# Decoder layer on eight cores: decay sums as split fp32r products, the first norm as stages, and new order tables

## The chip, the cores and the metric

The kernel runs on one Trainium2 chip, on all 8 cores, one batch element to each; the cores do not exchange data. A core has TensorE (PE, with its weight loads PEld), VectorE (DVE), ScalarE (ACT), GpSimd (POOL) and SyncE (SP), which issues the DMAs here. The metric is device time in microseconds of the slowest core.

## The reference, cut to what matters

`x` has 256 rows of 512 for each batch element. Three sublayers follow one another, each with a residual sum and a layer norm:

```python
x = _layernorm(x + _L0_attn_ref(x, ...))        # gated delta rule
x = _layernorm(x + _L0_xattn_ref(x, ctx_512, ...))  # latent cross attention
x = _layernorm(x + _L0_ffn_ref(x, ...))         # ternary feed forward

# inside the first: a causal convolution and silu on q, k, v, then per head and row
g = -jnp.exp(A_log) * jax.nn.softplus(hidden_states @ W_a + dt_bias)
S = S * jnp.exp(gt)[..., None, None]
v_adj = (vt - jnp.einsum('bhk,bhkv->bhv', kt, S)) * bt[..., None]
S = S + kt[..., None] * v_adj[..., None, :]
o = jnp.einsum('bhk,bhkv->bhv', qt, S)
```

The recurrence is done in two chunks of 128 rows. Within a chunk the factor between rows i and t is the exponential of a sum of `g` over the rows between them: these are the decay sums.

## The kernel before, in words

The program is `layer1`, `layer2` and `layer3`, one block each with five instruction streams. An engine runs its stream in order and waits on semaphores; a wait holds up all that is behind it on that engine.

**Layer 1** (`layer1`, from line 292) works in four groups `f` of four value heads and two key heads. For a group, `pj` projects eight tiles (two k, four v, two q) with fp32 split into a high and a low fp32r part: three products for each of four slices (`project`, line 546), half a tile a stage. ScalarE makes the high part of a weight tile (`split`), GpSimd the low part. ScalarE scales a projected tile by the convolution's last tap (`tap`), VectorE adds the other three (`conv`, line 1029 on), and `silu` follows. Then comes the front of a group: `pre` forms the masked gates, `kv` turns k and v, `decay` makes the decay sums on TensorE (line 596) and their exponentials on ScalarE, `krs`, `knorm` and `kht` norm and turn k, `kk` makes the products of keys with keys and queries. `jac` inverts the 16-row diagonal blocks in 15 steps, each a set of small products on TensorE and one addition on VectorE (`tc`, line 1071). `expand`, `turn`, and three levels `lev_y` and `lev_t` join the blocks to an inverse of 128 rows (`tt`). The back of a group is `solve0`, `solve1`, `solve2` for each of the two chunks, `state`, `ksqs`, `outs`, `onorm`, `ot`, `ot_gate`, `proj_out` and `acc`; `z` are the output gate's tiles. `busy` is a product whose result nobody reads (line 802). `context` and `context_keys` make keys and values for layer 2. The order of all of it is a table of words, `LAYER_1` (line 221): `run` (line 396) goes through it on every engine and calls the stage's function where that engine has one. So the table sets each engine's order, and through it who waits for what.

Decay sums before, lines 604 to 608: a product that writes the mask `never16` into a bank, then for each of four heads an fp32 product of `after` with the head's masked gates `bg`:

```python
for h in range(HG):
    ins = pe.matmul(bk[:, h * P:(h + 1) * P], after, bg[:, c, h, :],
                    start=False, stop=True, skip_group_check=True)
```

`bg` comes from GpSimd (`pre`, line 1185), two products of 128x512 a group, one for each chunk `c`.

Behind the table, as plain code, TensorE turns the normed rows for layer 2 (line 812 on), with nine products to pass the time; ScalarE and VectorE split them into `xh` and `xl`. Statistics and norm of the last `acc` stand in that stage on VectorE (line 1145 on), the root on GpSimd.

SyncE's loads of layer 1 are written in sequence (line 444 on). `load_o` and `load_z` wait until their single buffer is free, `load_qkv` for the group before the last.

**Layer 2** (`layer2`) works in eight pairs of heads `u` by a table `LAYER_2` (line 267): `A` queries from `x`, `B` three parts into the latent space, `rope` on VectorE and GpSimd, `C` to 64 dimensions, `D` scores, maxima and exponentials, `scale` (`pr`), `E` transposes, `F` context, `G` output. `split_q`, `split_k`, `split_o` split weights; `sign` turns feed-forward weights to their signs on ScalarE, from stages that DMAs fill. Its loads are issued by a loop over slots (line 1345 on). **Layer 3** is the feed forward and is not touched.

## Time and profile before

| | us |
|---|---|
| median of 3 runs (409.05 to 410.13) | 409.92 |
| the profiled execution, whole | 408.38 |
| its span on the slowest core, first to last instruction | 406.6 |
| TensorE busy | 372.2 |
| VectorE busy | 232.8 |
| ScalarE busy | 235.5 |
| GpSimd busy | 247.2 |

Times in the rows below count from the first instruction of core 3, the slowest. Layer 1 ends near 239 us, layer 2 near 370 us. A timeline row gives start, length, engine, line, what is written from what, and in brackets the engine's idle time before it with what ended it. A busy TensorE is not one at its peak: the ends of its products are modelled, and starts tell its pace.

### The profile page before, as it was taken

The page shows a single profiled execution, that of the slowest core. Times are in us where ns is not written, and L with a number is a line of the kernel's source. Part 1 is how long each engine was busy: PE and PEld are TensorE (multiplying, and loading weights), DVE is VectorE, ACT ScalarE, POOL GpSimd, SP SyncE. Part 2 cuts the span into 40 slices and gives each one's busy share as a digit, 9 for nine tenths or more (in the row PEclk, how much of TensorE's full clock was granted, in tenths as well). Part 3 has the DMA queues.
Part 4 walks back from the last instruction along what each step waited for, and adds up shares of the span by engine and source line. Part 5 has one row for each costly group of instructions (what it writes and reads, how often), then busy time and mean ns, then how long its engine had stood idle before and what let it go on. Part 6 is the DMA issues. An engine that isn't in the chain of part 4 may idle for free. (4 is left out here: it accounts for less than half of the span.)

```text
span 406.6 us, 7885 instructions; the slowest of 8 cores (402.5 to 406.6 us)
## 1 busy us (share of the span) xinstructions
PE 372.2 (92%) x3065; PEld 300.5 (74%) x3065; DVE 232.8 (57%) x466; ACT 235.5 (58%) x496; POOL 247.2 (61%) x215
## 2 busy tenths in 40 slices
PE   5789889999999999999999987799999999888993
PEld 3779678998689886985578556578887887556882
DVE  1565883587745877264543455537855686454634
ACT  3588547844677436755335325658867767436650
POOL 0377599578966599759605504847869853342332
PEclk9699999999999999999999989969999999999998
DMA  8999042000067000570024149987796762000001
GB/s 160 330 295 268 19 141 72 35 2 2 2 189 214 2 2 2 186 204 0 3 102 157 53 102 246 280 284 180 239 257 183 199 161 99 0 2 1 2 1 52
DMA packets 11701, 48.04 MB, mean 118 GB/s; under 512 B 1296, under 2 KB 1808, under 8 KB 9872
## 3 DMA queue, kind: packets, MB, share of 16 engines
q1 hardware_dynamic: 11664, 47.54, 39.8%
q8 instruction: 24, 0.39, 0.4%
q14 instruction: 13, 0.11, 0.1%
HBM read 47.01 MB, written 0.52 MB: 117 GB/s over the span
## 5 line engine op out<-in xcount | busy, mean ns | idle before, releaser
L1183 POOL TENSOR_TENSOR w_low<-wp,w_high 128x512 fp32r<-128x512 f32 x31 | 39.4, 1282 | 29.1 <-ACT w_high L867 29.0
L1676 POOL TENSOR_TENSOR rot<-rot 128x1024 f32<-128x1024 f32 (+1 forms) x16 | 29.5, 1847 | 37.0 <-DVE rot L1591 37.0
L556 PE MATMUL bank<-xh,w_high 128*128 128x256 f32 x192 | 42.6, 318 | 6.9 <-ACT w_high L867 3.0
L556 PE MATMUL bank<-xl,w_high 128*128 128x256 f32 x192 | 36.9, 288 | 0.0
L556 PE MATMUL bank<-xh,w_low 128*128 128x256 f32 x192 | 36.8, 287 | 0.0
L556 PEld LDWEIGHTS bank<-xh,w_high 128*128 128x128 f32 x192 | 29.7, 199 | 8.0 <-issue 5.4
L798 PE MATMUL bank<-wo,at 128*128 128x512 f32 x64 | 33.7, 621 | 0.0
L556 PEld LDWEIGHTS bank<-xh,w_low 128*128 128x128 f32 x192 | 29.6, 197 | 0.0
L556 PEld LDWEIGHTS bank<-xl,w_high 128*128 128x128 f32 x192 | 29.6, 197 | 0.0
L1035 DVE SCALAR_TENSOR_TENSOR yv<-bank,pack,yv 128x255 f32<-128x255 f32 (+2 forms) x48 | 22.7, 477 | 5.5 <-ACT yv L876 4.6
L651 PEld LDWEIGHTS bank<-tc,mneg 128*128 128x128 f16 x448 | 16.5, 96 | 12.4 <-DVE tc L1071 7.1
L1613 DVE TENSOR_TENSOR ll<-bank,lT 128x512 fp32r<-128x512 f32 x8 | 5.5, 692 | 34.1 <-ACT lT L1553 34.1
L867 ACT ACTIVATE w_high<-wp 128x512 fp32r<-128x512 f32 x32 | 19.1, 624 | 8.9 <-PE bank L556 4.8
L1071 DVE TENSOR_TENSOR tc<-bank,pack 128x128 f16<-128x128 f32 x56 | 16.1, 287 | 14.3 <-PE bank L651 13.8
L651 PE MATMUL bank<-tc,mneg 128*128 128x16 f16 x448 | 19.9, 170 | 3.0 <-DVE tc L1071 3.0
L1794 POOL TENSOR_TENSOR pl<-pf,ph 128x512 fp32r<-128x512 f32 (+1 forms) x8 | 9.9, 1238 | 20.9 <-ACT ph L1785 20.9
L1591 DVE TENSOR_TENSOR rot<-bank,sinq 128x512 f32<-128x512 f32 (+1 forms) x32 | 21.9, 685 | 0.5
L1240 POOL TENSOR_TENSOR v<-v,tk 128x512 f32<-128x512 f32 x4 | 5.1, 1286 | 26.1 <-DVE r L1131 26.1
L1183 POOL TENSOR_TENSOR w_low<-wz,w_high 128x512 fp32r<-128x512 f32 x16 | 20.3, 1288 | 0.0
L1394 PE MATMUL bank<-xh,w_high 128*128 128x256 f32 x64 | 18.7, 292 | 1.6 <-PEq L423 1.6
L876 ACT ACTIVATE yv<-bank,pack 128x256 f32<-128x256 f32 x16 | 7.6, 472 | 21.0 <-PE bank L556 21.0
L1589 DVE TENSOR_TENSOR rot<-bank,cosq 128x512 f32<-128x512 f32 x24 | 16.4, 684 | 5.1 <-PE bank L1428 4.1
(284 smaller groups left out, 1131.6 us busy)
## 6 DMA issues: line engine op xcount, KB each, us to landing
wp<-in_W_qkv SPq DMA_DIRECT2D x8, 512.0 KB, 12.1
wp<-in_W_qkv SPq DMA_DIRECT2D x4, 1024.0 KB, 13.2
wz<-in_W_z SPq DMA_DIRECT2D x4, 1024.0 KB, 9.4
wo<-in_W_out SPq DMA_DIRECT2D x4, 1024.0 KB, 10.1
wkq<-in_w_kc_q SPq DMA_DIRECT2D x4, 768.0 KB, 10.2
wkv<-in_WgT SPq DMA_DIRECT2D x6, 512.0 KB, 6.9
...
```

Source lines behind the costliest of these rows:

```text
L556: ins = pe.matmul(bank, w[:, k, :], x[:, k, :], start=(k == 0 and part == 0), stop=(k == DC - 1 and part == 2))
L651: ins = pe.matmul(FC[:, u * BLK:(u + 1) * BLK], mneg[0][:, u // HG, u % HG, :], unit16[:, u, :] if n == 0 else tc[:, u, :], start=not last ...
L798: ins = pe.matmul((Y, Z)[c], onT[q][:, c, h, :], wo[:, h, :], start=(h == 0), stop=(h == HG - 1))
L867: act.activation(wh[n % RING], raw_tile(n), ACT.Copy).then_inc(a_wh, 1)
L1035: dve.scalar_tensor_tensor(y[:, back:T], B[6 + c % 2][:, 0:T - back], cw[:, f, c, 3 - back:4 - back], y[:, back:T], ALU.mult, ALU.add).the ...
L1071: dve.tensor_tensor(tc, FC[:, 0:2 * HG * BLK].rearrange("p (h t) -> p h t", t=BLK), unit16, ALU.add).then_inc(d_j, 1)
L1183: pool.tensor_tensor(wl[n % RING], raw_tile(n), wh[n % RING].bitcast(F32), ALU.subtract).then_inc(g_wl, 1)
L1394: ins = pe.matmul(bA[:, h * T:(h + 1) * T], w[:, h, k, :], x[:, k, :], start=(k == 0 and s == 0), stop=(k == DC - 1 and s == 2))
L1589: dve.tensor_tensor(rot[:, j], src, over(cosq, whole), ALU.mult).then_inc(d_B, 1)
L1591: dve.tensor_tensor(rot2[partners, (1, 0, 2)[j]], src[rows], over(sinq, rows), ALU.mult).then_inc(d_B, 1)
L1676: pool.tensor_tensor(rot[:, tiles], rot[:, tiles], rot2[:, tiles], ALU.add).then_inc(g_rope, 1)
L1794: pool.tensor_tensor(pl[n % 2][:, tiles], pf[n % 2][:, tiles], ph[n % 2][:, tiles].bitcast(F32), ALU.subtract).then_inc(g_pl, 1)
```

## The change

- **Decay sums.** The gates are split once into a high fp32r part (`gate_high`) and a low one (`gate_low`), and `after` is copied to fp32r (`after_r`), three more steps of VectorE in `gate.2`. GpSimd now forms `bgh` from the high part in place of `bg`; VectorE forms `bgl` from the low part in a `pre` of its own. `decay` does two fp32r products of 512 columns, all four heads at once, in place of four fp32 ones of 128, and waits for `d_bg` too.
- **The first layer's norm as stages.** `apply`, `xturn`, `seed` and `warm` are words of the table. `warm` writes bank 7, and the transposes go to banks 2 to 5 instead of 0 to 3.
- **Tables.** `LAYER_1` and `LAYER_2` have the same work in a new order: seven of the 20 fillers `busy` of layer 1 stand ahead of the Jacobi chain, the other 13 within it or behind it; all 12 of layer 2 stand ahead of the first `E`, where six did. Layer 2's loads are a table too, `LOADS_2`. In layer 1's loads, `pack16`, `load_z(0)`, the context's loads and `load_o` change place; `load_o(2)` and `load_o(3)` come ahead of the first query weights.

```diff
...
-pj.1.2.0 split.11 silu.1.0 conv.1.1.1 pj.1.2.1 jac.0.0 busy.0.0 conv.1.1.2 jac.0.1 busy.0.1 conv.1.1.3 jac.0.2 busy.0.2 conv.1.2.1 jac.0.3 busy.0.3 at.0
+conv.1.0.3 decay.0.1 kht.0 pj.1.1.1 kk.0 pj.1.2.0 pj.1.2.1 conv.1.1.1 split.10 jac.0.0 conv.1.1.2 jac.0.1 conv.1.1.3
+busy.0.7 tap.1.1 busy.0.8 tap.1.2 jac.0.2 conv.1.2.1 busy.0.9 split.11 split.12 conv.1.2.2 pj.1.3.0 jac.0.3 pj.1.3.1
...
-A.0 B.0.0 sign.0.0 rope.0.0 sign.0.1 B.0.1 rope.0.1 sign.0.2 B.0.2 rope.0.2 A.1 split_q.2 B.1.0 split_k.2 C.0
-sign.1.0 rope.1.0 sign.1.1 B.1.1 rope.1.1 sign.1.2 D.0 busy.0.0 busy.0.1 B.1.2 busy.0.2 busy.0.3 rope.1.2 scale.0 A.2 busy.0.4 busy.0.5 split_q.3 split_o.0 E.0 busy.0.6 busy.0.7 B.2.0 busy.0.8 busy.0.9 F.0 busy.0.10 busy.0.11
...
+A.0 rope.0.0 sign.0.0 rope.0.1 sign.0.1 rope.0.2 B.0.0 B.0.1 split_q.2 A.1 B.0.2 sign.0.2 C.0 B.1.0 split_k.2
+rope.1.0 D.0 sign.1.0 busy.0.0 rope.1.1 rope.1.2 scale.0 B.1.1 busy.0.1 B.1.2 A.2 busy.0.2 busy.0.3 split_o.0
...
+LOADS_2 = """
+rope_table.0 rope_table.1 wr.0 wq.2 wk.1 wo.0 sign.3 wq.3 sign.4 wr.1 sign.5 wq.4 sign.6 wk.2 wo.2 wq.5 sign.7
...
+        gate_low = g1.rearrange("p t h -> p (t h)")
...
-        bg, dec, m = (sb(name, [P, 2, HG, P]) for name in ("bg", "dec", "m"))
+        bgh, bgl = (sb(name, [P, 2, HG, P], F32R) for name in ("bgh", "bgl"))
+        dec, m = (sb(name, [P, 2, HG, P]) for name in ("dec", "m"))
+        after_r, gate_high = sb("after_r", [P, P], F32R), sb("gate_high", [P, NT * HV], F32R)
...
-        turned = lambda t, half: B[2 * t + half][:, 0:2 * P].rearrange("p (k n) -> p k n", k=2)
+        turned = lambda t, half: B[2 + 2 * t + half][:, 0:2 * P].rearrange("p (k n) -> p k n", k=2)
...
                 load_z(1)
-                load_o(1)
                 sp.dma_start(e.ctx_rows[:, 0], a["ctx"]).then_inc(l_ctx, 16)
                 sp.dma_start(e.ctx_rows[:, 1], a["cosk"]).then_inc(l_ctx, 16)
                 sp.dma_start(e.ctx_rows[:, 2], a["sink"]).then_inc(l_ctx, 16)
                 sp.dma_start(e.wkv, a["w_kc_kv"]).then_inc(l_ctx, 16)
                 sp.dma_start(e.wkr, a["W_kr"]).then_inc(l_ctx, 16)
+                load_o(1)
                 load_z(2)
                 load_z(3)
+                load_o(2)
+                load_o(3)
                 tile_split(sp, place["pj", GRP - 1, 7])
                 sp.dma_start(e.wq_in, a["WqT"][0]).then_inc(e.first_wq, 16)
                 sp.dma_start(e.wkq, a["w_kc_q"][0]).then_inc(e.first_wkq, 16)
-                load_o(2)
-                load_o(3)
...
                 def decay(f, q, c):
                     pe.wait_ge(g_bg, f * 2 + c + 1)
+                    pe.wait_ge(d_bg, f * 2 + c + 1)
                     if c == 0:
                         pe.wait_ge(a_k, f + 1)
                     else:
...
                     bk = (FA, FB)[c]
                     pe.matmul(bk, ident16, never16.rearrange("p h t -> p (h t)"),
                               start=True, stop=True, skip_group_check=True)
-                    for h in range(HG):
-                        ins = pe.matmul(bk[:, h * P:(h + 1) * P], after, bg[:, c, h, :],
+                    for part in (bgh, bgl):
+                        ins = pe.matmul(bk, after_r, part[:, c].rearrange("p h t -> p (h t)"),
                                         start=False, stop=True, skip_group_check=True)
                     ins.then_inc(p_diff, 1)
...
+                def xturn(t):
                     pe.wait_ge(norm.done, t + 1)
                     for k in range(DC):
                         ins = pe.transpose(turned(t, k // 2)[:, k % 2, :], xacc[:, t, k * P:(k + 1) * P], ident)
                         if k % 2:
                             ins.then_inc(e.x_turned, 1)
-                    if t == 0:
-                        pe.wait_ge(a_kv, NT * GRP)
-                        pe.matmul(B[6], ident, xacc[:, 0, :], start=True, stop=False)
-                        keep_warm(e, pe, Y[:, 0:e.warm.shape[1]], 9)
+                def seed(t):
+                    pe.wait_ge(a_kv, NT * GRP)
+                    pe.wait_ge(norm.done, 1)
+                    pe.matmul(B[6], ident, xacc[:, 0, :], start=True, stop=False)
+                def busy(n):
+                    pe.matmul(X[:, 0:2 * P], e.ident16, e.warm[:, 0:2 * P], start=True, stop=True)
+                def warm(n):
+                    pe.wait_ge(a_kv, NT * GRP)
+                    pe.matmul(B[7], e.ident16, e.warm, start=True, stop=True)
...
+                def xturn(t):
+                    for half in range(2):
+                        act.wait_ge(e.x_turned, 2 * t + half + 1)
+                        act.activation(turned_to(xh, t, half), turned(t, half), ACT.Copy).then_inc(e.x_high, 1)
...
+                        step(dve.tensor_copy, gate_high, gate)
+                        step(dve.tensor_tensor, gate_low, gate, gate_high.bitcast(F32), ALU.subtract)
+                        step(dve.tensor_copy, after_r, after)
...
+                def pre(f, q):
+                    wait(dve, p_diff, f * 2)
+                    for c in range(2):
+                        dve.tensor_tensor(bgl[:, c], upto.unsqueeze(1).broadcast_to([P, HG, P]), col(gate_low, f, c),
+                                          ALU.mult).then_inc(d_bg, 1)
...
-                        norm.apply(dve, row, row, c)
+                def apply(t):
+                    norm.apply(dve, xacc[:, t, :], xacc[:, t, :], t)
+                def xturn(t):
+                    for half in range(2):
+                        dve.wait_ge(e.x_high, 2 * t + half + 1)
+                        dve.tensor_tensor(turned_to(xl, t, half), turned(t, half), turned_to(xh, t, half).bitcast(F32),
+                                          ALU.subtract).then_inc(e.x_low, 1)
...
-                        pool.wait_ge(d_pre, 10)
+                        pool.wait_ge(d_pre, 13)
-                        pool.tensor_tensor(bg[:, c], every(upto), col(gate, f, c), ALU.mult).then_inc(g_bg, 1)
+                        pool.tensor_tensor(bgh[:, c], every(upto), col(gate_high.bitcast(F32), f, c), ALU.mult).then_inc(g_bg, 1)
...
+                    sp.dma_start((cosq, sinq)[n], a[("cosq", "sinq")[n]]).then_inc(l_c, 16)
+                loads = dict(rope_table=rope_table, wr=rope_weights, wq=query_weights, wk=key_weights, wo=output_weights,
+                             sign=signs)
+                for name, n in stages(LOADS_2):
+                    loads[name](n)
...
```

TensorE in the first layer, around the decay sums of group 1 (`c` is the right side of a solve, `w0` and `w` its results, `mi` and `tt` matrices of the solve, `kd` the scaled keys). Before:

```order
L737 MATMUL bank<-w,mi 128x128 [waits g_mi,a_w0]
L737 MATMUL bank<-w,mi 128x128 x3
L604 MATMUL bank<-pack 128x512 [waits a_k,g_bg]
L607 MATMUL bank<-bg,pack 128x128 x4
L737 MATMUL bank<-c,tt 128x128 [waits d_r]
L737 MATMUL bank<-c,tt 128x128 x3
L604 MATMUL bank<-pack 128x512 [waits a_r16,a_v,g_bg]
L607 MATMUL bank<-bg,pack 128x128 x4
L617 MATMUL bank<-ones,qsq 128x1 [waits a_v,g_qsq]
L617 MATMUL bank<-ones,qsq 128x1 x3
L737 MATMUL bank<-w,kd 128x128 [waits g_kd,d_w]
```

And after:

```order
L756 MATMUL bank<-w,mi 128x128 [waits g_mi,a_w0]
L756 MATMUL bank<-w,mi 128x128 x3
L623 MATMUL bank<-pack 128x512 [waits a_k,d_bg,g_bg]
L626 MATMUL bank<-bgh,after_r 128x512
L626 MATMUL bank<-bgl,after_r 128x512
L756 MATMUL bank<-c,tt 128x128 [waits d_r]
L756 MATMUL bank<-c,tt 128x128 x3
L636 MATMUL bank<-ones,qsq 128x1 [waits a_v,g_qsq]
L636 MATMUL bank<-ones,qsq 128x1 x3
L756 MATMUL bank<-w,kd 128x128 [waits g_kd,d_w]
L756 MATMUL bank<-w,kd 128x128 x3
L623 MATMUL bank<-pack 128x512 [waits a_v,a_r16,d_bg,g_bg]
```

The first decay sums stand where they stood, with two products for four; the second moved behind the product with `kd`.

ScalarE at the start of layer 2 (`wkh` and `w_high` are high parts of weights, `qT` and `qr` copies of queries, `wg` and `wu` signs of feed-forward weights; the rows that write `bank4` and `bank5` are the exponentials). Before:

```order
L1504 ACTIVATE wkh0<-wkq 128x1536
L1526 ACTIVATE qT<-bank0 128x512
L1520 ACTIVATE wg<-wkv 128x1024 x2
L1520 ACTIVATE wu<-wkr 128x1024
L1526 ACTIVATE qT<-bank0 128x512
L1509 ACTIVATE w_high<-wp1 128x1024
L1504 ACTIVATE wkh1<-wkq 128x1536
L1532 ACTIVATE qr<-bank3 128x256
L1520 ACTIVATE wu<-wkv 128x1024
L1520 ACTIVATE wg<-wkv 128x1024
L1520 ACTIVATE wg<-wkr 128x1024
L1539 ACT_TABLE_LOAD
```

And after:

```order
L1549 ACTIVATE wkh0<-wkq 128x1536
L1571 ACTIVATE qT<-bank0 128x512
L1565 ACTIVATE wg<-wkv 128x1024 x2
L1554 ACTIVATE w_high<-wp1 128x1024
L1571 ACTIVATE qT<-bank0 128x512
L1565 ACTIVATE wu<-wkr 128x1024
L1577 ACTIVATE qr<-bank3 128x256
L1549 ACTIVATE wkh1<-wkq 128x1536
L1584 ACT_TABLE_LOAD
L1584 ACTIVATE bank4,sm<-bank4,mx 128x256 x2
L1584 ACTIVATE bank5,sm<-bank5,mx 128x256 x2
L1565 ACTIVATE wu<-wkv 128x1024
```

Three sign conversions that stood ahead of the table load and the first exponentials now stand behind them.

## Rows read from the trace of the kernel before

**Rows 1.** page: busy time of TensorE and its granted clock in 40 slices

```profile
PE 372.2 (92%) x3065; PEld 300.5 (74%) x3065; DVE 232.8 (57%) x466; ACT 235.5 (58%) x496; POOL 247.2 (61%) x215
...
PEclk9699999999999999999999989969999999999998
```

**Rows 2.** table by stretch: stretch, length, busy PE PEld DVE ACT POOL (count), clock, DMA, GB/s

```profile
40.00:50.00 10.00, 8.32 (x121) 7.08 (x120) 9.01 (x23) 5.07 (x9) 5.28 (x5) 1.00 0.03 9
...
290.00:300.00 10.00, 10.00 (x69) 8.30 (x68) 5.53 (x11) 6.21 (x15) 7.93 (x4) 1.00 0.91 301
...
340.00:350.00 10.00, 8.68 (x49) 6.42 (x50) 7.05 (x13) 7.07 (x16) 5.99 (x3) 1.00 0.00 0
```

**Rows 3.** waits of TensorE: total us, times, longest

```profile
PE bank L1446 <- DVE pr L1608: 4.9, 3, 3.5
...
PE bank L651 <- DVE tc L1071: 3.0, 9, 0.6
...
PE bank L737 <- DVE tt L1114: 1.0, 2, 0.5
```

**Rows 4.** timeline, start of layer 2: start, length, engine, line; idle time before and releaser

```profile
248.91 3.63 POOL L1676 TENSOR_TENSOR rot<-rot 128x1024 f32<-128x1024 f32 x2 [12.52 <-DVE rot L1591]
...
249.45 1.41 DVE L1591 TENSOR_TENSOR rot<-bank,sinq 64x512 f32<-64x512 f32 x2
...
251.32 1.02 PE L1399 MATMUL bank<-xacc,pack 128*128 128x512 f32 x2
...
256.18 1.13 PE L1438 MATMUL bank<-wp,qr 64*128 64x256 f32 x8
...
257.86 1.28 DVE L1598 TENSOR_REDUCE mx<-bank 128x2 f32<-128x512 f32 x2
...
259.55 1.06 ACT L1520 ACTIVATE wg<-wkv 128x1024 fp8e4<-128x1024 f32 x1 [1.29 <-DMA wkv<-in_WgT]
...
263.13 0.45 ACT L1539 ACTIVATE bank<-bank,mx 128x256 f32<-128x256 f32 x1
...
265.14 1.11 PE L1446 MATMUL bank<-pack,pr 128*128 128x128 f32 x4 [3.49 <-DVE pr L1608]
```

**Rows 5.** table by stretch, TensorE alone: busy, clock, DMA, GB/s

```profile
264.00:265.00 1.00, 0.00 (x0) 0.63 0.97 326
...
271.00:272.00 1.00, 1.00 (x7) 0.96 1.09 242
```

**Rows 6.** timeline, group 1's solve and decay sums

```profile
71.29 0.69 DVE L1121 TENSOR_TENSOR c<-v,bank 128x512 f16<-128x512 f32 x1 [2.82 <-PE bank L737]
...
71.31 1.05 PE L607 MATMUL bank<-bg,pack 128*128 128x128 f32 x8
...
72.20 0.39 PE L737 MATMUL bank<-c,tt 128*128 128x128 f16 x4
```

**Rows 7.** timeline of TensorE, end of layer 2

```profile
346.48 1.45 PE L1446 MATMUL bank<-pack,pr 128*128 128x128 f32 x8 [1.18 <-DVE pr L1608]
...
351.81 1.13 PE L1438 MATMUL bank<-wp,qr 64*128 64x256 f32 x8 [0.48 <-ACT qr L1532]
...
360.51 0.62 PE L1469 MATMUL bank<-wol,lT 128*128 128x512 f32 x2
...
360.97 0.62 PE L1469 MATMUL bank<-woh,ll 128*128 128x512 f32 x2
```

**Rows 8.** groups by line and form: count, busy us, mean ns, idle before

```profile
L1131 DVE TENSOR_TENSOR r<-v,tk 128x512 f16<-128x512 f32 x4 | 2.8, 692 | 0.1
...
L1191 POOL TENSOR_TENSOR bg<-pack,gate 128x512 f32<-128x512 f32 x8 | 8.2, 1047 | 0.0
```

**Rows 9.** timeline of SyncE's queue, the last two loads of wo

```profile
167.76 41.81 SPq L442 DMA_DIRECT2D wo<-in_W_out  x2
```

**Rows 10.** groups by line and form, an fp32 product of 512 columns

```profile
L529 PE MATMUL bank<-wkv,kvrT 128*128 128x512 f32 x16 | 7.8, 611 | 0.0
```

More of the change, by code:

```diff
@@ L265 @@
[L265 to L268 removed]
+gate.0.0 pj.0.0.0 pj.0.0.1 pj.0.1.0 gate.0.1 tap.0.0 gate.0.2 conv.0.0.1 gate.0.3 gate.0.4 conv.0.0.2 split.2
+conv.0.0.3 pj.0.1.1 conv.0.1.1 conv.0.1.2 tap.0.1 pj.0.2.0 split.3 split.4 split.5 tap.0.2 conv.0.1.3 busy.0.0
@@ new lines @@
+expand.0 pj.1.6.1 split.15 busy.0.14 jac.0.14 silu.1.0 silu.1.1 pj.1.7.0 busy.0.15 busy.0.16 conv.1.6.1 split.16
+tap.1.6 busy.0.17 busy.0.18 turn.0 kdec.0 mask.0.2 split.17 split.18 pj.1.7.1 plus_one.0 busy.0.19 tap.1.7
+conv.1.6.2 lev_y.0.0 conv.1.6.3 lev_t.0.0 conv.1.7.1 split.19 conv.1.7.2 silu.1.2 z.0.0 lev_y.0.1 silu_q.1
+conv.1.7.3 lev_t.0.1 split.20 split.21 z.0.1 lev_y.0.2 z.0.2 lev_t.0.2 z.0.3 solve0.0.0 kv.1 squares.1 solve1.0.0
+krs.1 decay.1.0 solve2.0.0 ssq.1 state.0.0 knorm.1 decay.1.1 kht.1 split.22 state.0.1 kk.1 ksqs.0 split.23 pj.2.0.0
@@ new lines @@
+jac.1.11 conv.2.4.2 pj.2.5.1 jac.1.12 ot.0.1 conv.2.4.3 conv.2.5.1 jac.1.13 conv.2.5.2 proj_out.0.0.1 jac.1.14
+expand.1 silu.2.1 tap.2.6 tap.2.7 pj.2.6.0 conv.2.5.3 split.30 pj.2.6.1 turn.1 pj.2.7.0 conv.2.6.1 pj.2.7.1
+ot_gate.0.1 lev_y.1.0 silu.2.2 proj_out.0.0.2 conv.2.6.2 lev_t.1.0 proj_out.0.1.0 kdec.1 lev_y.1.1 conv.2.6.3
+split.31 proj_out.0.0.3 lev_t.1.1 conv.2.7.1 proj_out.0.1.1 lev_y.1.2 acc.0.0 proj_out.0.1.2 lev_t.1.2
+proj_out.0.1.3 acc.0.1 solve0.1.0 plus_one.1 conv.2.7.2 kv.2 conv.2.7.3 solve1.1.0 pre.2 silu_q.2 z.1.0 squares.2
@@ new lines @@
+proj_out.1.1.2 conv.3.6.3 lev_t.2.2 proj_out.1.1.3 conv.3.7.1 tap.3.7 acc.1.1 solve0.2.0 kv.3 silu_q.3 conv.3.7.2
+squares.3 conv.3.7.3 solve1.2.0 krs.3 z.2.0 kdec.3 z.2.1 knorm.3 decay.3.0 ssq.3 solve2.2.0 decay.3.1 kht.3 split.43
+state.2.0 onorm.2.0 kk.3 state.2.1 ksqs.2 jac.3.0 z.2.2 jac.3.1 mask.3.1 z.2.3 solve0.2.1 jac.3.2 context.0.0
+jac.3.3 solve1.2.1 plus_one.3 jac.3.4 context.0.1 jac.3.5 split.44 ot.2.0 jac.3.6 solve2.2.1 ot_gate.2.0 jac.3.7
+context.0.2 at.3 jac.3.8 split.45 osum.2 outs.2 jac.3.9 context.0.3 jac.3.10 proj_out.2.0.0 jac.3.11 jac.3.12
@@ new lines @@
+proj_out.2.0.1 jac.3.13 ot.2.1 expand.3 jac.3.14 ot_gate.2.1 context.0.4 turn.3 proj_out.2.1.0 lev_y.3.0
+proj_out.2.0.2 lev_t.3.0 proj_out.2.1.1 lev_y.3.1 lev_t.3.1 z.3.0 onorm.2.1 lev_y.3.2 mask.3.2 proj_out.2.0.3
+split.46 lev_t.3.2 acc.2.0 proj_out.2.1.2 solve0.3.0 proj_out.2.1.3 acc.2.1 solve1.3.0 z.3.1 solve2.3.0 split.47
+context_keys.0.0 state.3.0 state.3.1 ksqs.3 z.3.2 solve0.3.1 z.3.3 solve1.3.1 onorm.3.0 context_keys.0.1 solve2.3.1
+first_queries.0.0 onorm.3.1 osum.3 ot.3.0 ot_gate.3.0 outs.3 context_keys.0.2 proj_out.3.0.0 first_queries.0.1
@@ L383, in layer1 @@
         PROJ = set("pj tap conv silu".split())
[L384 removed]
+        ONCE = set("busy warm split gate context context_rows context_keys first_queries apply xturn seed".split())
         program = list(stages(LAYER_1))
@@ L800, in proj_out @@
                         ins.then_inc(p_out, 1)
-                def busy(n):
-                    pe.matmul(X[:, 0:2 * P], e.ident16, e.warm[:, 0:2 * P], start=True, stop=True)
-                run(pe, dict(busy=busy, gate=gate_, context=context, context_keys=context_keys, z=zt, pj=pj, kv=kv, ssq=ssq_,
-                             decay=decay, kht=kht, kk=kk, jac=jac, turn=turn, lev_y=lev_y,
-                             lev_t=lev_t, solve0=solve0, solve1=solve1, solve2=solve2, state=state, ksqs=ksqs,
-                             outs=outs, ot=ot, proj_out=proj_out))
-                for t in range(NT):
+                def xturn(t):
                     pe.wait_ge(norm.done, t + 1)
```

174 lines of the change are left out of this document (74 added, 100 removed).

## Prediction

> **What bounds the kernel now.** I read the page's busy shares first, then the table by stretch, TensorE's waits, and the timelines around the longest of them. TensorE is busy 92% of the 406.6 us span and its granted clock is near full nearly everywhere [rows 1]. In the stretch 290 to 300 us it is busy throughout; in 40 to 50 us, in the Jacobi chain, only 8.32 of 10 us, while VectorE there reaches 9.01; in 340 to 350 us, at the second layer's end, 8.68 [rows 2]. So a cut in TensorE's own work pays where it never waits, and a new order pays where it does. Three groups of waits are within this change's reach [rows 3]: 4.9 us for the softmax of the second layer (`pr`), 3.0 us for the Jacobi steps (`tc`, nine times), 1.0 us for `tt` ahead of the solves. The longest single wait is 3.49 us at 265.14 [rows 4]; behind it the granted clock falls, to 0.63 as a mean of 264 to 265 us and back to 0.96 in 271 to 272 us [rows 5]. Those are the two levels, 1.2 and 2.4 GHz, and the engine had stood still before it fell.
>
> **Decay sums.** Each of the 8 stages loses four fp32 products of 128 columns and gains two fp32r products of 512. The old four take 71.31 to 72.20, so 0.89 us [rows 6]. A pair of fp32r products of 512 columns in the second layer starts at 360.51 and the next pair at 360.97 [rows 7], 0.23 us each, so the new two take 0.46 us. That saves 0.43 x 8 = 3.4 us of TensorE's time. Not all reaches the end: in group 1 the next product waits for `c`, which VectorE starts at 71.29 and works on for 0.69 us [rows 6]. It lands at 71.98; with the decay done at 71.77, some 0.2 of the first 0.43 us turn into a wait. Later in that chain stand the table load, the exponentials and `khT`, which do not get shorter. In groups 2 and 3 tiles of `z` are placed behind the solves as cover. I take half, 1.7 us, with 0 and 3.4 as ends.
>
> **VectorE's and GpSimd's part.** GpSimd keeps two products a group (`bgh` for `bg`, 1.05 us each [rows 8]); VectorE gains two, priced by `r<-v,tk`, which also reads two operands from SBUF: 0.69 us [rows 8]. That is 8 x 0.69 = 5.5 us, besides three steps of 32 to 128 columns at the start, where the queue stands for weights anyway. The cover is TensorE's queue: `pre.2` stands between `solve1.1.0` and `solve2.1.0`, with a whole `z` tile queued behind the solve; `pre.1` stands ahead of `expand.0`, with half a tile and four fillers ahead of `turn.0`; `pre.0` ahead of `ssq.0`. If the cover were gone each would cost its 1.4 us. I take +0.5 us, ends 0 and 5.5. Two-operand work on VectorE beside GpSimd shows no stretching in the rows: 0.692 us as a mean with next to no idle time ahead, against 0.69 for `c`, which reads one operand from PSUM [rows 6, 8]. The Trainium skill (SBUF — State Buffer, Who interferes with whom) says that a VectorE instruction with two SBUF inputs contends with a GpSimd instruction that reads SBUF. By it, `bgl` and `bgh` of a group, when issued together, would go one after the other: up to 1.4 us later for a group's decay, 5.5 us in all if nothing covered it, and the time would be near 406.5 us instead.
>
> **Jacobi chain and levels of group 0.** All 20 fillers stay (`busy`), 7 of them now ahead of the chain. Seven pairs of steps had no projection half between them, now six; one more half (`pj.1.6.1`) lies inside the chain; `z.0.3` goes ahead of `solve0.0.0`, over one of the two 0.5 us waits for `tt` [rows 3]. Against that, `lev_y` and `lev_t` stand side by side without a filler. Of the 3.0 us I count half, 1.5 us; ends 0 and 3.
>
> **Late in layer 1.** `proj_out.2.1.2` goes ahead of `solve0.3.0` (the other 0.5 us for `tt` [rows 3]), `ot.3.0` ahead of `outs.3`; `lev_t.3.1` loses its cover. Net -1.0 us, ends 0 and 2. The norm as stages moves VectorE's low parts of half 0 into a gap; the chain statistics, root, apply, transposes stays: 0.
>
> **Loads.** SP now waits with `load_o(3)` for the third group's output ahead of the first query weights; the row of the two `wo` loads shows that wait (41.81 us from 167.76 to the end of the second issue [rows 9]). So `wq_in` and `wkq` leave some 42 us later than the start of that row, at about 210 us, and only the last stages of layer 1 and layer 2 read them. I cost this at nothing; cover gone, `first_queries` and the layer's end slip one for one.
>
> **Start of layer 2.** Before, the scores start at 256.18, the maxima at 257.86, but ScalarE stands in sign conversions that wait for their DMA (one at 259.55 after 1.29 us idle), and starts the exponentials only at 263.13 [rows 4]. Now the conversions stand behind the exponentials, the table can load early, and the maxima come ahead of `rope.1.1`. In their place is a new wait: `A.1` with its seed goes ahead of `B.0.2`. Before, `B.0.2` came first and the seed began at 251.32 [rows 4]; now `B.0.2` is last and ends at about that time, since a wait of 0.7 us ahead of it is filled. VectorE's last rope part then needs some 2.1 us (the 1.41 of its two half products [rows 4] and 0.69 as in rows 6), GpSimd 1.2 more (its two sums take 3.63 together, the first twice as large [rows 4]), and `C.0`, now ahead of `B.1.0`, can end no earlier than 255.3, having waited about 2.6 us. The scores come at 256.1 as before, the maxima at 257.4, the exponentials at 258.1 to 259.9 (0.45 us each [rows 4]), and VectorE, after 3.3 us of rope (three whole products and the two half ones), has the first `pr` so that the transposes begin at 263.0: 2.1 us earlier than 265.14 [rows 4]. Six more fillers are done by then (256 columns, so 0.12 us each, half of the products of rows 7): together 2.8 us. The slow spell of rows 5 lasts from 264.3 to 271.1 by the two means, 6.8 us of work at half speed; if the clock stays up, 3.4 us of it are saved too: together 6.2. If the wait at `C.0` pulls it down instead, 2.8 alone. I take 4.5.
>
> **End of layer 2.** `C.7` goes ahead of `E.6` and `D.7` behind `F.6`: the 0.48 us for `qr` vanishes and 0.9 us of work comes into the 1.18 us for `pr` [rows 7]. I take 1.2, ends 0 and 2.
>
> **The rest of the tables** is reordered in stretches that are full now [rows 2]; nothing is to be had there and small waits may come: +1.0, ends 0 and 3.
>
> **Sum:** -1.7 + 0.5 - 1.5 - 1.0 - 4.5 - 1.2 + 1.0 = -8.4 us. The profiled execution took 408.4 us, 1.5 below the median of 409.9. So 400.0 beside it and **401.5 us** on the median. The cheap ends add up to -16.6 us, 393 us on the median. The dear ends, with VectorE's left at 0.5, add up to +0.7, 410.6 us.
>
> **Rivals.**
> 1. The wait at `C.0` lowers the clock. For it: 2.6 us stand between the wait of 1.18 us [rows 7], in whose stretch, 340 to 350 us, the clock stayed at 1.00 [rows 2], and that of 3.49 us, behind which it fell [rows 4, 5]. Time: 401.5 + 1.7 = 403.2 us. Chance 0.21.
> 2. Slower: the clock falls in the Jacobi chain of group 0, 41 to 68 us, because seven fillers have left it. One spell like that of rows 5 costs 3.4 us; it decides from the third on, 401.5 + 10.2 = 411.7 us, and four, all of that stretch, give 415.1. Against it: halves of projections stand between most steps, and the nine waits of 0.3 us on average [rows 3] left it at 1.00 in 40 to 50 us [rows 2]. Chance 0.11.
> 3. The gains are given back: the decay's time returns as waits for `c` and the exponentials, the wait of `E.0` returns at `C.0` with its slow spell, and new order waits eat the rest: about 409.5 us. Chance 0.08.
> 4. The change does not do what it says: the new products run at the fp32 pace of 7.8/8 = 0.98 us for 512 columns [rows 10]. Then a stage takes 1.96 instead of 0.89, 8.5 us in all instead of a gain of 1.7: 411.7 us. Against: fp32r products are at 0.23 us in rows 7. Chance 0.02.
>
> **Numbers.** The forecast has 0.58. Faster by over 0.3% (1.2 us, about what a measurement of this kernel can tell from no change): 0.58 + 0.21 = 0.79. Within: 0.08. Slower: 0.11 + 0.02 = 0.13. The range 394 to 411 leaves out the very best ends and most of rivals 2 and 4.
>
> **What would show it.** Decay: pairs of fp32r products 0.23 us apart, and a wait for `c` behind the first. Start of layer 2: exponentials directly behind the maxima, a wait near 2.6 us in the `wqr` products, none above 1 us at the first `pr` transposes, and the clock level in the 10 us behind. Group 0: waits for `tc` near 1.5 us. End: no wait for `qr`. The forecast is wrong if `first_queries` waits for its DMA, if `pr` is still waited for by over 3 us, or if the granted clock is low between 41 and 68 us.

## The result and the profile after

The changed kernel takes 399.5 us as the median of its runs against 410.0 before: a ratio of 0.974, with a 95% interval of 0.972 to 0.977. The forecast was 401.5 in a range of 394 to 411. The profiled execution took 399.1 us, with a span of 397.3 on the slowest core, number 5; before it was 406.6, on core 3. One of the four runs of the changed kernel (418.5 us) and, on the chip of `old1_memset`, `best2`, `b_layer1` and `a1_behind` below, all runs of the kernel before but one and all of `b_layer1` had the clock of some cores low, so no ratio is given for these four, and where single cores are compared there, they are ones that kept their clock.

The page, TensorE's busy time and its granted clock in 40 slices, against [rows 1]:

```profile
PE 369.1 (93%) x3017; PEld 294.5 (74%) x3017; DVE 239.3 (60%) x477; ACT 233.6 (59%) x496; POOL 249.1 (63%) x215
...
PEclk9589999999999999999999999899999999999998
```

TensorE is busy 3.1 us less in a span that is 9.3 us shorter: so 6.2 us of its idle time went, and the rest is work, or work at a low clock. VectorE gained 6.5 us and GpSimd 1.9.

The starts of some products, worked out from the timelines of the eight cores (median, and the slowest core of each kernel), tell where the time went:

| start of | before | after | before, core 3 | after, core 5 |
|---|---|---|---|---|
| group 0's first Jacobi product | 41.7 | 41.4 | 42.1 | 42.9 |
| group 0's first solve | 68.2 | 69.2 | 68.7 | 70.7 |
| the first queries of layer 2 (`A.0`) | 239.0 | 235.7 | 239.3 | 237.1 |
| `B` in layer 2 | 243.7 | 241.1 | 245.4 | 241.5 |
| the first softmax transposes (`E.0`) | 263.9 | 260.4 | 265.1 | 260.9 |
| layer 3 | 367.5 | 360.1 | 370.0 | 360.8 |
| end of the last instruction | 404.0 | 396.7 | 406.6 | 397.3 |

On the slowest cores 3.8 us are won ahead of `B` and 5.4 between `B` and layer 3; layer 3 is as long as before. Of the 3.8 us, 1.6 lie in `A.0`: core 3 had a low clock there before (from 240.4 us, 3.4 us long), core 5 has none now. Either kernel has such a stretch on some cores (four before, three now), and from `A.0` to `B` these take 6.0 to 6.1 us where the others take 4.4 to 4.5. Up to `A.0` layer 1 itself is 3.3 us shorter as the median of the cores. None of that comes from group 0, whose way from its first Jacobi product to its first solve takes 27.8 us where it took 26.5; all of it comes behind that solve, which starts 1.0 us later than before.

TensorE's waits (total us, times, longest), against [rows 3]:

```profile
PE bank L1473 <- POOL rot L1721: 2.5, 2, 2.0
PE bank L670 <- DVE tc L1106: 2.1, 7, 0.4
...
PE bank L1491 <- DVE pr L1653: 0.3, 1, 0.3
```

The 4.9 us for `pr` are down to 0.3 and those for `tt` are gone from the list. The first row is new: it is the wait at `C.0`, for the rotated queries.

The start of layer 2 on core 5, against [rows 4] (start, length, engine, line, idle time before and its releaser):

```profile
248.06 1.08 PE L1473 MATMUL bank<-rot,wqr 128*64 128x256 f32 x8 [0.47 <-POOL rot L1721]
251.16 0.65 PE L1473 MATMUL bank<-rot,wqr 128*64 128x256 f32 x4 [2.01 <-POOL rot L1721]
...
253.32 2.00 PE L1483 MATMUL bank<-wp,qr 64*128 64x256 f32 x8
...
249.84 1.27 POOL L1721 TENSOR_TENSOR rot<-rot 128x512 f32<-128x512 f32 x1 [1.92 <-DVE rot L1636]
...
255.35 1.29 DVE L1643 TENSOR_REDUCE mx<-bank 128x2 f32<-128x512 f32 x2 [0.64 <-PE bank L1483]
...
256.08 0.45 ACT L1584 ACTIVATE bank<-bank,mx 128x256 f32<-128x256 f32 x1 [1.17 <-DVE mx L1643]
...
260.85 1.35 PE L1491 MATMUL bank<-pack,pr 128*128 128x128 f32 x7
```

The exponentials stand directly behind the maxima (256.08 behind 255.35), and the first transposes have no wait named ahead of them. TensorE waits 0.47 + 2.01 = 2.5 us in `C.0` instead, and the eight score products at 253.32 take 2.00 us where such a group takes 1.13 [rows 4, 7]: they run at a low clock.

That clock differs by core. The stretch 251 to 256 us, TensorE alone, on core 5 and on core 3:

```profile
core 5: us, PE busy (x), PEclk, DMA share, GB/s
251.00:256.00 5.00, 4.84 (x25) 0.66 0.98 338
...
core 3: us, PE busy (x), PEclk, DMA share, GB/s
251.00:256.00 5.00, 5.00 (x44) 1.00 1.02 321
```

Cores 0, 2, 4, 5 and 7 have such a low stretch behind `C.0`; from the first `B` to the first transposes they take 19.3 to 19.4 us. Cores 1, 3 and 6 have none and take 17.9.

The decay sums of group 1, against [rows 6]:

```profile
73.18 0.38 PE L623 MATMUL bank<-pack 128*128 128x512 f16 x1
...
73.21 0.58 PE L626 MATMUL bank<-bgh,after_r 128*128 128x512 f32 x1
...
73.38 0.69 DVE L1156 TENSOR_TENSOR c<-v,bank 128x512 f16<-128x512 f32 x1 [3.76 <-PE bank L756]
...
73.63 0.40 PE L626 MATMUL bank<-bgl,after_r 128*128 128x512 f32 x1
...
74.12 0.23 PEld L756 LDWEIGHTS bank<-c,tt 128*128 128x128 f16 x4 [0.53 <-DVE c L1156]
```

From the mask's product at 73.18 to the second of the new ones are 0.45 us; where nothing is waited for the stage, mask included, takes 0.68 us against 1.11 before. Here the next product waits for `c`: 0.94 in all.

VectorE's low product of the gates, beside GpSimd in group 2 (`qsq` are squares, GpSimd's next work):

```profile
115.19 2.03 POOL L1229 TENSOR_TENSOR bgh<-pack,gate_high 128x512 fp32r<-128x512 f32 x2
117.19 1.48 POOL L1234 TENSOR_TENSOR qsq<-yq 128x512 f32<-128x512 f32 x1
...
116.70 2.52 DVE L1061 TENSOR_TENSOR bgl<-pack,g 128x512 fp32r<-128x512 f32 x2
```

These two took 1.08 and 1.52 us, 2.52 together, and GpSimd's own `qsq` took 1.48 us where it takes 1.04 to 1.06 in the other groups. The engines took turns: the first `bgl` ends at 117.77, 0.55 us behind GpSimd's second `bgh` (117.22), `qsq` 0.90 behind that (118.67), and the second `bgl` again 0.55 behind `qsq` (119.22). In groups 0, 1 and 3 `bgl` runs behind `bgh` and takes 0.68 us each.

The end of layer 2, against [rows 7]:

```profile
339.14 1.09 PE L1491 MATMUL bank<-pack,pr 128*128 128x128 f32 x8
...
342.47 1.13 PE L1483 MATMUL bank<-wp,qr 64*128 64x256 f32 x8
...
346.53 0.66 PE L1491 MATMUL bank<-pack,pr 128*128 128x128 f32 x4
347.44 0.66 PE L1491 MATMUL bank<-pack,pr 128*128 128x128 f32 x4 [0.26 <-DVE pr L1653]
```

The scores `D.7` (342.47) no longer wait for `qr`, nor does `E.6` (339.14) for `pr`, where it waited 1.18 us [rows 7]. The 0.26 us ahead of `E.7`'s second half stood in the kernel before too, at 356.62. A new wait of 0.34 us for `pT` follows `E.6`.

### The profile page after: what moved, and what is told of

Same layout as the page of the kernel before. It is cut to its first block and busy times, and to the rows that moved or that the text cites. A ratio compares the mean times of both kernels' runs of the same rounds, so it can differ in the third digit from the quotient of the medians.

```text
span 397.3 us, 7805 instructions; the slowest of 8 cores (393.7 to 397.3 us)
## 1 busy us (share of the span) xinstructions
PE 369.1 (93%) x3017; PEld 294.5 (74%) x3017; DVE 239.3 (60%) x477; ACT 233.6 (59%) x496; POOL 249.1 (63%) x215
## 5 line engine op out<-in xcount | busy, mean ns | idle before, releaser
L574 PEld LDWEIGHTS bank<-xh,w_high 128*128 128x128 f32 x192 | 29.9, 200 | 5.8 <-issue 3.9
L574 PEld LDWEIGHTS bank<-xl,w_high 128*128 128x128 f32 x192 | 29.9, 198 | 0.0
L670 PEld LDWEIGHTS bank<-tc,mneg 128*128 128x128 f16 x448 | 16.2, 96 | 11.2 <-DVE tc L1106 6.0
L1106 DVE TENSOR_TENSOR tc<-bank,pack 128x128 f16<-128x128 f32 x56 | 16.1, 288 | 13.7 <-PE bank L670 13.3
L1584 ACT ACTIVATE bank<-bank,mx 128x256 f32<-128x256 f32 x32 | 14.3, 446 | 8.6 <-DVE mx L1643 8.6
L1257 POOL TENSOR_TENSOR mneg<-m,pack 128x512 f16<-128x512 f32 x16 | 18.3, 1161 | 0.0
```

The lines of the kernel that those rows point to most:

```text
L574: ins = pe.matmul(bank, w[:, k, :], x[:, k, :], start=(k == 0 and part == 0), stop=(k == DC - 1 and part == 2))
L670: ins = pe.matmul(FC[:, u * BLK:(u + 1) * BLK], mneg[0][:, u // HG, u % HG, :], unit16[:, u, :] if n == 0 else tc[:, u, :], start=not last ...
L1106: dve.tensor_tensor(tc, FC[:, 0:2 * HG * BLK].rearrange("p (h t) -> p h t", t=BLK), unit16, ALU.add).then_inc(d_j, 1)
L1257: pool.tensor_tensor(mneg[l][:, c], m[:, c], every(masks16[:, l, :]), ALU.mult).then_inc(g_mask, 1)
```

## The experiments

**Taking one part back.** Three kernels each undo one of the three parts of the change. In the first the decay stages have their old form:

```diff
...
-                    for part in (bgh, bgl):
-                        ins = pe.matmul(bk, after_r, part[:, c].rearrange("p h t -> p (h t)"),
+                    for h in range(HG):
+                        ins = pe.matmul(bk[:, h * P:(h + 1) * P], after, bg[:, c, h, :],
...
```

> The changed kernel with the four fp32 products of 128 columns back in every decay stage, and without the steps on VectorE that feed the new ones; every table as changed. Theory (the trace of the changed kernel: eight stages of 0.68 to 1.30 us, 6.6 in all, against 9.1 before): 2 to 2.7 us slower than the changed kernel, so 401.5 to 402.2 us where that one takes 399.5, a ratio to the kernel before of 0.979 to 0.981. The forecast's own term was 1.7, less 0.5 for VectorE: 400.7 us. Rival, that the saved time had turned into waits for the right side of the solve: no difference, ratio 0.974.

Measured: ratio 0.981 (0.978 to 0.984), 400.8 us. By the two ratios that is 0.7% or 2.7 us over the changed kernel, with 1.5 us of uncertainty either way; the two times alone, 400.8 and 399.5, are nearer, and 400.8 lies below the 401.5 to 402.2 expected. The intervals of the ratios do not meet, so the rival falls. Its trace up to `A.0` is 2.1 us longer as the median of the cores, some 1.8 of it in groups 2 and 3.

The second has the old order and the old loads of layer 1, with the norm's stages at the table's end:

```diff
...
-conv.1.0.3 decay.0.1 kht.0 pj.1.1.1 kk.0 pj.1.2.0 pj.1.2.1 conv.1.1.1 split.10 jac.0.0 conv.1.1.2 jac.0.1 conv.1.1.3
...
+pj.1.2.0 split.11 silu.1.0 conv.1.1.1 pj.1.2.1 jac.0.0 busy.0.0 conv.1.1.2 jac.0.1 busy.0.1 conv.1.1.3 jac.0.2 busy.0.2 conv.1.2.1 jac.0.3 busy.0.3 at.0
...
+xturn.0.0 seed.0.0 warm.0.0 warm.0.1 warm.0.2 warm.0.3 warm.0.4 warm.0.5 warm.0.6 warm.0.7 warm.0.8 xturn.0.1
...
```

> The changed kernel with the first layer's old table and old order of loads; the stages of the norm stand at the table's end in the order of the old plain code; the decay and the second layer as changed. The forecast's terms for the first layer's order (-1.5 for the Jacobi chain, -1.0 late, +1.0 for the rest) give 1.5 us slower than the changed kernel, 401.0 us. Theory from the trace, in which layer 1 without decay is as long as before: no difference, 399.0 to 400.0 us. Rival, that the old loads make the second layer's first weights early and so help: faster by up to 1 us.

Measured: ratio 1.024 (1.021 to 1.027), 418.5 us. All that was expected was wrong, and by far: without its new order the change makes the kernel slower than it was. `B` in layer 2 starts at 257.7 us (median of the cores), against 243.7 before and 241.1 after. The groups by line and form on its slowest core show where (count, busy us, mean ns):

```profile
L1055 DVE TENSOR_TENSOR bgl<-pack,g 128x512 fp32r<-128x512 f32 x8 | 12.2, 1558 | 0.0
L1017 DVE CAST after_r<-pack 128x128 fp32r<-128x128 f32 x1 | 1.2, 1221 | 0.0
...
L1223 POOL TENSOR_TENSOR bgh<-pack,gate_high 128x512 fp32r<-128x512 f32 x8 | 10.9, 1376 | 0.0
```

The low product takes 1.56 us as a mean, over twice its 0.68 alone. The high one on GpSimd takes 1.38 instead of 1.04, and the small copy `after_r` 1.22 instead of the 0.23 us that it takes in the changed kernel. In this order VectorE's products run while GpSimd works, on its own `bgh` in every group; behind them the convolutions come late. Five cores then have a low clock for 6.8 to 10.2 us between 35 and 48 us, where the kernel before has one of 3.4 us on two. Of the 14.0 us, 6.4 are lost by group 0's first Jacobi product (48.1 against 41.7).

The third has the old table and loop of loads of layer 2:

```diff
...
-                for name, n in stages(LOADS_2):
-                    loads[name](n)
+                for slot in range(-3, PAIRS + 1):
...
```

> The changed kernel with the second layer's old table and its old loop of loads. The forecast's terms (-4.5 at the start, -1.2 at the end): 5.7 us slower than the changed kernel, 405.2 us, ratio 0.988, with a wait of over 3 us at the first transposes of the softmax and the granted clock low behind it. Rival, that the first layer and the decay gave most: 1 to 3 us slower, 400.5 to 402.5 us.

Measured: ratio 0.992 (0.989 to 0.995), 405.4 us, so 1.8% or 7 us over the changed kernel by the two ratios, 5.9 by the two times. The rival falls. The expected wait is there (TensorE's waits):

```profile
PE bank L1483 <- DVE pr L1645: 5.4, 3, 4.0
```

**Parts alone.** The kernel before with layer 2's new table and loads only, the third kernel's diff the other way round:

> The kernel before with only the second layer's new table and loads. If the parts add up, it gains what the changed kernel lost without them (0.992 against 0.974 of the kernel before, so 1.8%, 7 us; by the forecast 5.7): ratio 0.982 to 0.987, 402.5 to 404.5 us. Rival, that the second layer's gain rests on the first layer's new loads (the first query weights issued late) or its norm stages: ratio over 0.99.

Measured: ratio 0.986 (0.983 to 0.988), so 6 us faster than the kernel before. It stands by itself, as expected.

The kernel before with layer 1's new order and norm stages only:

> The kernel before with only the first layer's new table, loads and stages of the norm; decay and second layer as before. The forecast's terms for it are -1.5, -1.0 and +1.0: 1.5 us faster, ratio 0.9963; by the trace of the kernel without the new decay (layer 2's first product at 242.27 us as the median of the cores, against 243.70) 1.4 us: the same. Rival, that the new table is there to carry the new decay and costs something by itself: ratio 1.000 to 1.005.

Its time (424 us) is not compared, as said with the result. Up to layer 2 its trace can be read: `B` starts at 242.2 us as the median of the cores, 1.5 earlier than before. That agrees with the forecast's terms, and is one profiled execution. Over all runs, the 24 cores that kept their clock (a mean over 0.96) took 403.2 us as the median, where 54 such cores of the kernel before took 405.8. So the table does not cost anything by itself, as the rival had it.

The changed kernel beside some of these, on the same chip:

> The changed kernel once more, as the measure for the kernels that run beside it: 0.974 of the kernel before. Nothing is told apart by it alone.

Measured: ratio 0.978 (0.975 to 0.980), where 0.974 (0.972 to 0.977) was measured first. On this chip the cores take 103 to 106 us from the first transposes to layer 3, where they took 99.5 to 99.9, so kernels are best compared with those beside them on one chip.

**Why the decay is dear under the old order.** The low product moved to GpSimd:

```diff
-                        dve.tensor_tensor(bgl[:, c], upto.unsqueeze(1).broadcast_to([P, HG, P]), col(gate_low, f, c),
-                                          ALU.mult).then_inc(d_bg, 1)
+                        pool.tensor_tensor(bgl[:, c], every(upto), col(gate_low, f, c), ALU.mult).then_inc(d_bg, 1)
```

> The kernel with the first layer's old table and loads (ratio 1.024), but with the low product of the gates on GpSimd, behind the high one, instead of on VectorE. Theory: what makes the new decay so dear under the old table is that the low product on VectorE and the products on GpSimd read SBUF at the same time (there 1.2 to 1.9 us instead of 0.68 for the low one, 1.5 instead of 1.04 for the high one), and the convolutions and the clock behind it. With both on GpSimd nothing overlaps: at least half of the 18 us to the changed kernel comes back, 400 to 409 us, with the high products at 1.04 us again. Rival: the old order of the table and loads does it, or the time that VectorE works and not the overlap: then GpSimd's own 8.3 us more cost as much, 415 us or more.

Measured: ratio 1.009 (1.007 to 1.011). The high product is back at 1.06 us, but only 1.5%, 6 us, came back by the two ratios (417.1 us on a chip where the kernel before takes 413.5), less than the half that the theory asked for and more than the rival allowed. The copy is at 0.23 on two cores and stayed at 1.22 to 1.29 on the other six. GpSimd's queue had become the wait: its split weights (`w_low`) now come 1.3 to 1.9 us late for two of the projections. The experiment exchanges one cost for another, so it does not settle the size.

So VectorE kept the job, but without reading anything:

```diff
-                        dve.tensor_tensor(bgl[:, c], upto.unsqueeze(1).broadcast_to([P, HG, P]), col(gate_low, f, c),
-                                          ALU.mult).then_inc(d_bg, 1)
+                        dve.memset(bgl[:, c].bitcast(F32), 0.0).then_inc(d_bg, 1)
```

> The kernel with the first layer's old table and loads (ratio 1.024), but VectorE writes zeros to the low gates instead of forming them from two operands in SBUF; so the low product adds nothing to the decay sums, and everything else is done as before. Theory (both operands from SBUF, beside a GpSimd product that reads SBUF too, make both slow): the high products on GpSimd take 1.04 us again where they took 1.5, the write takes no longer beside them than alone, and at least 10 of the 15 us by which the decay made the old table slower come back: ratio 0.985 to 1.000, 404 to 410 us beside 410. Rival, that any 1.0 to 1.4 us of VectorE's time a group at that place of the old table costs it: ratio 1.015 to 1.024.

```profile
L1055 DVE MEMSET bgl<- 128x512 f32 x8 | 3.9, 485 | 0.4
L1017 DVE CAST after_r<-pack 128x128 fp32r<-128x128 f32 x1 | 1.2, 1220 | 0.0
...
L1222 POOL TENSOR_TENSOR bgh<-pack,gate_high 128x512 fp32r<-128x512 f32 x8 | 8.2, 1045 | 0.0
```

Measured: 406.5 us, where the one comparable run of the kernel before on that chip took 411.5. That is within the 404 to 410 us expected, and the rival falls. `B` starts at 248.2 us instead of 257.7: 9.5 of the 14.0 us that layer 1 had lost are back. The high product stands at 1.045 beside the writes, which take their 0.485 throughout. A write is 0.2 us shorter than the product alone, 1.6 us in all eight, so up to that much of the 9.5 is mere length; the rest is what goes with the shared reading, the low clock behind it included. The 4.5 us that stay are not settled; 3.3 of them are lost by group 0's first Jacobi product (45.0 against 41.7 before), where the copy, still at 1.22 on all cores but one, and the old loads may be parts.

**The wait at `C.0`.** Sixteen more fillers in it:

```diff
-A.0 rope.0.0 sign.0.0 rope.0.1 sign.0.1 rope.0.2 B.0.0 B.0.1 split_q.2 A.1 B.0.2 sign.0.2 C.0 B.1.0 split_k.2
+A.0 rope.0.0 sign.0.0 rope.0.1 sign.0.1 rope.0.2 B.0.0 B.0.1 split_q.2 A.1 B.0.2 busy.0.12 busy.0.13 busy.0.14 busy.0.15 busy.0.16 busy.0.17 busy.0.18 busy.0.19 busy.0.20 busy.0.21 busy.0.22 busy.0.23 busy.0.24 busy.0.25 busy.0.26 busy.0.27 sign.0.2 C.0 B.1.0 split_k.2
```

> The changed kernel with sixteen more fillers of 256 columns between the last part of B of the first pair and its C, where TensorE stands for 2.5 us. Theory, that this wait lowers the granted clock on the cores that set the end (a low stretch from 251 to 256 us on cores 0, 2, 4, 5 and 7, worth 1.7 us each; cores 1, 3 and 6 without it are 2.6 to 3.6 us shorter): that stretch goes and the time falls by 1 to 1.7 us, to 397.8 to 398.5 us. Rival, that the low stretch has another cause, or that the 0.5 to 1 us of waiting that is left is enough for it: 399.5 us, and the low stretch still there.

The stretch 251 to 256 us on core 5:

```profile
251.00:256.00 5.00, 4.27 (x33) 1.00 0.94 284
```

The low stretch is gone on all eight cores, and each takes 17.9 us from the first `B` to the first transposes. So the standing still brought it. The time, 398.3 us and a ratio of 0.975 (0.973 to 0.977), does not tell the two kernels apart. In that run three cores had a low clock in group 0's Jacobi chain, from 44 to 51 us, which made the way to the first solve 2.1 us longer (29.9 against 27.8), and two others had it in `A.0`, parts of the program that are the same in both.

The queries of the second pair behind `B.0.2` again, first with ScalarE's split behind them and eight fillers:

```diff
-A.0 rope.0.0 sign.0.0 rope.0.1 sign.0.1 rope.0.2 B.0.0 B.0.1 split_q.2 A.1 B.0.2 sign.0.2 C.0 B.1.0 split_k.2
+A.0 rope.0.0 sign.0.0 rope.0.1 sign.0.1 rope.0.2 B.0.0 B.0.1 busy.0.12 busy.0.13 busy.0.14 busy.0.15 busy.0.16 busy.0.17 busy.0.18 busy.0.19 B.0.2 A.1 split_q.2 C.0 sign.0.2 B.1.0 split_k.2
```

> The changed kernel with the second pair's queries behind B's last part of the first pair again, eight fillers ahead of that part, and ScalarE's split of the third query weights behind the copy of the second pair's queries. From the trace of the changed kernel: B's part can start at 244.2 instead of 246.3, the last rotation lands at about 249.2 instead of 251.1, the wait of 2.5 us at C goes but for 1.2 us ahead of B's part, which the fillers cover. Theory, that the wait at C sets the start of the scores and lowers the clock: 2 to 3.7 us faster than the changed kernel, 396 to 397.5 us. Rival, that the scores are not what the first transposes wait for: only the low clock's 1.7 us or nothing, 397.8 to 399.5 us.

Measured: ratio 0.972 (0.970 to 0.975) where the changed kernel beside it had 0.978, so 2.2 us faster by the two ratios, the low end of what was expected. From `B` to the first transposes it takes 16.2 us as the median of the cores.

Then the order of TensorE's stages alone:

```diff
-A.0 rope.0.0 sign.0.0 rope.0.1 sign.0.1 rope.0.2 B.0.0 B.0.1 split_q.2 A.1 B.0.2 sign.0.2 C.0 B.1.0 split_k.2
+A.0 rope.0.0 sign.0.0 rope.0.1 sign.0.1 rope.0.2 B.0.0 B.0.1 split_q.2 B.0.2 A.1 sign.0.2 C.0 B.1.0 split_k.2
```

> The changed kernel with only TensorE's order at the start of layer 2 put back: the second pair's queries behind B's last part of the first pair, without fillers and with ScalarE's order as changed, so that ScalarE's split of the third query weights, which waits for its DMA until 248.7 us, stands ahead of the copy of the second pair's queries. If the wait at C is what counts, it keeps most of the gain of a1_best (ratio 0.972 where the changed kernel had 0.978 on that chip): 1 to 2.5 us faster than the changed kernel, 0.968 to 0.972 where that is 0.974. Rival, that the copy behind the DMA moves the wait to the scores: within 0.5 us of the changed kernel.

Measured: 398.2 us, 1.3 less than the changed kernel's 399.5 on another chip, with no ratio. The trace is plainer: 16.1 to 17.4 us on the same way, and ahead of `B.0.2` the wait that the changed order fills:

```profile
246.10 0.38 PE L1459 MATMUL bank<-qT,wkh 128*128 128x256 f32 x1 [1.73 <-DVE rot L1636]
```

That wait is the cheaper one: as the median of the cores the way from `B` to the first transposes is 16.3 us, against 16.2 in `a1_best` and 19.3 in the changed kernel, so by the trace most of the gain is the order's.

**The best of these with still more fillers**, at the start and in the Jacobi chain:

```diff
...
-                        stay_busy(0)
+                        stay_busy(8)
...
-conv.1.0.3 decay.0.1 kht.0 pj.1.1.1 kk.0 pj.1.2.0 pj.1.2.1 conv.1.1.1 split.10 jac.0.0 conv.1.1.2 jac.0.1 conv.1.1.3
...
+conv.1.0.3 decay.0.1 kht.0 pj.1.1.1 kk.0 pj.1.2.0 pj.1.2.1 conv.1.1.1 split.10 jac.0.0 conv.1.1.2 busy.0.20 busy.0.21 busy.0.22 jac.0.1 conv.1.1.3
...
```

> The kernel a1_best (ratio 0.972) with more fillers where TensorE stands: eight of 512 columns ahead of the first projection, in the wait of 3.4 us for the first weights, and 20 of 256 columns between the steps of group 0's Jacobi chain. If such waits pull the granted clock down, the low stretches from 8 to 23 us (1.7 to 6.8 us on each core) and near 44 to 51 us (3.4 us on some) become fewer, and the time falls by 2 to 4 us: ratio 0.962 to 0.968. Rival, that the low stretches come all the same, or that the fillers delay the chain: 0.971 to 0.975.

Measured: 397.6 us (397.3 to 397.9) on the chip of the last kernel, without a ratio; 0.6 less than that one. So the 2 to 4 us expected did not come. The clock answers:

```profile
PEclk9989999999999999999999998999999999999999
```

Summing the share of the clock that was not granted, the cores of the changed kernel lose 1.7 to 6.8 us between 8 and 23 us; here they lose 0 to 3.4. Neither profile has a low clock near 44 to 51 us, and the fillers in the chain cost something: from the first Jacobi product to the first solve it takes 28.1 to 28.2 us, against 27.8. Group 0's first Jacobi product starts at 41.6 us as the median of the cores, as in the changed kernel (41.4), so in these first 40 us the time seems to be set in the main by something other than TensorE's clock. The DMA share from 10 to 40 us is 0.97 to 1.01 on core 3 of the changed kernel, so the weights' loads may set it; that was not tried. This kernel has the lowest time of all. With the ratio of `a1_best` beside it, the order and the fillers at the start of layer 2 are an improvement of some 2 us over the change.

## Why the prediction was right or wrong

- **Decay sums, -1.7 us: right in sign, a little small.** A stage saves the 0.43 us as worked out. In group 1 0.3 us of it went to waiting for `c`, and in groups 0 and 1 0.6 and 0.2 to waiting for `kraw`; groups 2 and 3 keep all. Layer 1 without the new decay is 2.1 us longer in the trace; by the two ratios the whole kernel is 2.7 us longer.
- **VectorE's low product, +0.5 (0 to 5.5): this step failed, though the changed kernel hides it.** "Two-operand work on VectorE beside GpSimd shows no stretching in the rows" rested on `r<-v,tk` at 0.692 us [rows 8]. But three of the four run while GpSimd stands and waits for just this instruction (GpSimd's waits: total us, times, longest). The fourth, at 129.40 us, meets a GpSimd product of four columns and then the start of `o`, and there it is `o` that is longer: 1.11 us where the other seven take 1.04.

```profile
POOL v L1240 <- DVE r L1131: 26.1, 3, 17.6
```

  So the row's mean was no evidence. In the changed kernel six of eight low products hardly meet one of GpSimd and take 0.68 us, two take 1.1 and 1.5; under the old order they take 1.56 as a mean and slow GpSimd too. My upper end for the term, 5.5 us, had no room for the 14 us that the order before the change pays. The rule that I weighed and set aside, the Trainium skill's (SBUF — State Buffer, Who interferes with whom), says that a VectorE instruction with two inputs from SBUF contends with a GpSimd instruction that reads SBUF. The trace agrees, by 0.68 against 1.56 us and 1.045 against 1.38, and by the turns that the two engines take in group 2. The 406.5 us worked out beside it did not come, since the new table puts the two products of a group one behind the other in three of four groups.
- **Layer 1's order, -1.5, -1.0 and +1.0 us: right as a sum, by luck.** Two traces give it 1.4 and 1.5 us, at the start of `B` in `no_decay` and `b_layer1`. But the term for group 0's Jacobi chain is wrong. Of the 3.0 us of waits for `tc` only 2.2 lay in group 0, where they fell to 1.7; with the others, TensorE's waits from the first Jacobi product to the first solve fell from 3.7 to 3.5 us, 0.2 where I counted 1.5. That stretch even grew, by 1.3 us (1.1 without the new decay), with 12 more products of `z.0.3` in it, which take 1.4 us, and seven fillers fewer. What layer 1 won lies behind it. What I did not see either is that the same order is worth 19 us once the new decay is in: the terms do not add up, they depend on one another.
- **Loads, put at nothing: held.** `wq_in` leaves at 207.4 us (about 210 forecast), and no `first_queries` waits for its DMA.
- **Start of layer 2, -4.5 us: the mechanism was right, and rival 1 came with it on five cores.** The exponentials moved behind the maxima, the wait of 3.49 us went with the low clock behind it, and `C.0` waits 2.5 us (2.6 forecast). From `B` to the first transposes core 3 took 19.8 before and takes 17.9 now, with six more fillers in it: 1.9 and 0.7 against the forecast of 2.1 and 0.7. But on the slower cores the wait lowers the clock and takes 1.4 us of it back, the case to which I gave 0.21 beside the forecast's 0.58. The slow spell behind `E.0` was sized too high. I counted 3.4 us for 6.8 us at the low level. From the first transposes to layer 3 the kernel before takes 104.1 to 104.9 us on the three cores with a spell of that length and 102.7 to 102.9 on those with none, so it cost 1.3 to 2.1 us there, 2.1 on core 3. The time came out below both forecasts all the same, because of the next term.
- **End of layer 2, -1.2 us: too small.** From the first transposes to layer 3 the cores without a low clock behind the wait took 102.7 to 102.9 us before, and all take 99.5 to 99.9 now: 3 us, of which 0.7 are the six fillers that stand ahead now. The 2.3 that are left are twice the term: the two waits, 1.66 us, are gone but for the new 0.34, which makes 1.3; where the other 1.0 comes from is open. And the +1.0 for the rest of the tables was a loss that did not come there.
- **Rival 2, the clock in the Jacobi chain:** not in the changed kernel's first profile, but in other runs with this layer 1 (`fill_c0`, `after_again`, `a1_behind` among them) one spell of 6.8 us on one to three cores. It made the chain 2.1 us longer, not the 3.4 that I counted, and never came near the third spell from which it would decide. That seven fillers left the chain is not shown as its cause: the kernel before has a spell of 3.4 us there on two cores.
- **Rivals 3 and 4** fell: the gains were not given back, and the new products, whose stage takes 0.68 us with the mask, are at the fp32r pace.

So the total came within 2 us of the forecast partly by luck: too much was counted for the Jacobi chain and the slow spell, too little for the decay sums and the end of layer 2.
